# K and Q feature matmuls as batches of four in two row groups of the array, with two numerator banks

### Which function is being tuned?

```python
# x: (8, 8192, 1024); 16 heads of 64; 256 features
xn = layernorm(x)
q, k, v = (xn @ W + b, split into heads, for Wq, Wk, Wv)
q_prime = exp(einsum('bnhd,df->bnhf', q, wq_feat))
k_prime = exp(einsum('bnhd,df->bnhf', k, wk_feat))
D_inv = 1 / (einsum('bnhf,bhf->bnh', q_prime, k_prime.sum(axis=1)) + 1e-6)
context = einsum('bnhf,bnhd->bhfd', k_prime, v)
attn = einsum('bnhf,bhfd,bnh->bnhd', q_prime, context, D_inv) @ Wproj + bproj
ffn = xn @ W.T + b + (xn @ V_r) @ C.T          # rank 32
out = x + attn + ffn
```

### Which lines change?

- `wkbd` and `wqz` become `wk2` and `wq2`: the same 64-row weights twice, in partitions 0 to 63 and 64 to 127.
- `k_features` and `q_features` make the four banks of a pair of heads at once, every fourth step, each matmul over 64 rows (K: 8 of 256 columns, Q: 4 of 512), with the two row groups in turn and in different banks. A batch waits until all four banks of the one before have been read.
- Q has four feature banks instead of three, the numerators two instead of three. The reciprocal of the denominators (exp of minus ln) is made per head on 64 partitions instead of per pair on 128, and `y_out` runs per head.
- Tile 2: its statistics are taken in one go at step 0 of stage 1, its mean row comes at step 4 instead of 9, and the loads of tile 3 are issued ahead of the rows of tile 2 instead of behind them.

```diff
-        wqz = cstb[:, 512:1024]
+        wk2 = cstb[:, 0:256]
+        wq2 = cstb[:, 512:768]
         idn = cstb[:, 1024:1152]
         xb = [sb(f"xb{i}", [128, NC, T], F32) for i in range(2)]
...
-        QF = banks[2:5]
-        NUM = banks[5:8]
+        QF = banks[2:6]
+        NUM = banks[6:8]
...
+            def next_loads(t):
+                if t + 1 < NT:
+                    sp.wait_ge(v_st, t - 1)
+                    token_rows(t + 1)
+                    if t == 2:
+                        sp.wait_ge(a_px, 8)
+                    else:
+                        sp.wait_ge(v_xn, xn_count(t - 1, 7))
+                    x_tile(t + 1)
             for t in range(2, NT):
+                if t == 2:
+                    next_loads(t)
                 sp.wait_ge(v_rr, t - 1)
                 sp.dma_start(d_rows[t].rearrange("k (p j) -> p k j", p=128),
...
                 sp.dma_start(rb[:, 2 * (t % 2):2 * (t % 2) + 2, :],
                              d_rows[t:t + 1, :, :].to_broadcast([128, 2, T])).then_inc(
                     rb_in[t % 2], 16)
-                if t + 1 < NT:
-                    sp.wait_ge(v_st, t - 1)
-                    token_rows(t + 1)
-                    if t == 2:
-                        sp.wait_ge(a_px, 8)
-                    else:
-                        sp.wait_ge(v_xn, xn_count(t - 1, 7))
-                    x_tile(t + 1)
+                if t > 2:
+                    next_loads(t)
...
         def tensor_program(pe):
-            def k_feature(n):
-                s, p, tc = n // 32, (n % 32) // 4, n % 4
-                if tc == 0:
-                    pe.wait_ge(a_kt, 8 * s + p + 1)
-                if n >= 4:
-                    pe.wait_ge(a_kp, n - 3)
-                if n == 0:
+            def k_features(P):
+                s, p = P // 8, P % 8
+                pe.wait_ge(a_kt, P + 1)
+                if P >= 1:
+                    pe.wait_ge(a_kp, 4 * P)
+                if P == 0:
                     pe.wait_ge(v_xn, xn_count(1, 7))
                     pe.wait_ge(a_xn, 4)
-                pe.matmul(KF[n % 4][:], kt[s % 2][:, p, 128 * tc:128 * (tc + 1)], wkbd,
-                          start=True, stop=True).then_inc(p_kf, 1)
+                for tc in range(4):
+                    for hh in range(2):
+                        mm = pe.matmul(KF[2 * hh + tc // 2][:, 256 * (tc % 2):256 * (tc % 2 + 1)],
+                                       kt[s % 2][64 * hh:64 * hh + 64, p, 128 * tc:128 * (tc + 1)],
+                                       wk2[64 * hh:64 * hh + 64, :], start=True, stop=True)
+                        if tc % 2 == 1:
+                            mm.then_inc(p_kf, 1)
...
-                if j < 2:
-                    pe.wait_ge(a_kp, 4 * P + 2 * j + 2)
+                pe.wait_ge(a_kp, 4 * P + j + 1)
                 hh = j // 2
                 for tc in (2 * (j % 2), 2 * (j % 2) + 1):
                     mm = pe.matmul(CX[P % 2][:, 256 * hh:256 * (hh + 1)],
                                    vaug[s % 2][:, tc, 2 * p + hh, :],
-                                   kp[(4 * P + tc) % 8][:, 256 * hh:256 * (hh + 1)],
+                                   kp[(4 * P + j) % 8][:, 256 * (tc % 2):256 * (tc % 2 + 1)],
                                    start=(tc == 0), stop=(tc == 3))
...
+                    if s >= 1 and i % 4 == 0:
+                        k_features(n // 4)
                     kv_matmuls(s, i // 2, i % 2)
                     if n >= 4:
...
                 mm.then_inc(p_dn, 1)
-            def q_feature(m):
-                s, h, fc = m // 32, (m % 32) // 2, m % 2
-                if m % 4 == 0:
-                    pe.wait_ge(v_dn, (h // 2 + 1) if s == 0 else dense_base(s - 1) + h // 2 + 1)
-                if m >= 3:
-                    pe.wait_ge(a_qp, m - 2)
-                pe.matmul(QF[m % 3][:], wqz[:, 256 * (h % 2) + 128 * fc:
-                                            256 * (h % 2) + 128 * (fc + 1)],
-                          kt[s % 2][:, h // 2, :], start=True, stop=True).then_inc(p_qf, 1)
+            def q_features(P):
+                s, p = P // 8, P % 8
+                pe.wait_ge(v_dn, (p + 1) if s == 0 else dense_base(s - 1) + p + 1)
+                if P >= 1:
+                    pe.wait_ge(a_qp, 4 * P)
+                for fc in range(2):
+                    for hh in range(2):
+                        pe.matmul(QF[2 * hh + fc][:],
+                                  wq2[64 * hh:64 * hh + 64, 128 * fc:128 * (fc + 1)],
+                                  kt[s % 2][64 * hh:64 * hh + 64, p, :],
+                                  start=True, stop=True).then_inc(p_qf, 1)
             def numerator(m):
                 H, fc = m // 2, m % 2
                 h = H % 16
-                if fc == 0 and H >= 3:
-                    pe.wait_ge(v_y, H - 2)
+                if fc == 0 and H >= 2:
+                    pe.wait_ge(v_y, H - 1)
                 pe.wait_ge(a_qp, m + 1)
-                mm = pe.matmul(NUM[H % 3][:],
+                mm = pe.matmul(NUM[H % 2][:],
                                ctxF[:, 256 * h + 128 * fc:256 * h + 128 * (fc + 1)],
                                kp[m % 8][:], start=(fc == 0), stop=(fc == 1))
...
-                        q_feature(m)
+                        if u % 4 == 0:
+                            q_features(m // 4)
                         for k in range(dense_before(s, u), dense_before(s, u + 1)):
                             dense(s, k)
...
                     if s == 1:
-                        if i < 8:
-                            stats(2, i)
-                        if i == 8:
+                        if i == 0:
+                            for k in range(8):
+                                stats(2, k)
                             moments(2)
-                        if i == 9:
+                        if i == 4:
                             mean_row(2)
                         if 15 <= i < 31 and i % 2 == 1:
...
             def y_out(H):
                 t, h = H // 16, H % 16
                 sl = slice(64 * (h % 2), 64 * (h % 2) + 64)
-                if h % 2 == 0:
-                    ve.wait_ge(a_R, H // 2 + 1)
+                ve.wait_ge(a_R, H + 1)
                 if h == 0:
                     if t == 0:
                         ve.wait_ge(p_cx, 32 * NT)
                     if t >= 2:
                         ve.wait_ge(p_dn, dense_base(t))
-                ve.tensor_mul(yT[t % 2][sl, h // 2, :], NUM[H % 3][sl, :],
+                ve.tensor_mul(yT[t % 2][sl, h // 2, :], NUM[H % 2][sl, :],
                               rb[sl, 2 + (H // 2) % 2, :]).then_inc(v_y, 1)
...
-                    H = 16 * s + u // 2 - 4
-                    if u % 2 == 0 and H >= 0 and H % 2 == 0 and H < 16 * NT:
-                        y_out(H)
-                        y_out(H + 1)
+                    P = 8 * s + u // 4
+                    if u % 4 == 0 and 2 <= P < 8 * NT + 2:
+                        y_out(2 * (P - 2) + 1)
+                    if u % 4 == 2 and 1 <= P < 8 * NT + 1:
+                        y_out(2 * (P - 1))
...
             def k_exp(n):
-                P, tc = n // 4, n % 4
-                ac.wait_ge(p_kf, n + 1)
+                ac.wait_ge(p_kf, 4 * (n // 4) + (1, 3, 3, 4)[n % 4])
                 if n >= 8:
-                    ac.wait_ge(p_cx, 4 * P - 5 + tc // 2)
+                    ac.wait_ge(p_cx, n - 7)
                 ac.activation(kp[n % 8][:], KF[n % 4][:], AF.Exp).then_inc(a_kp, 1)
...
-                        if i == 9:
+                        if i == 3:
                             inv_std(2)
                         if i == 31:
...
-                ac.wait_ge(p_qf, m + 1)
+                ac.wait_ge(p_qf, 4 * (m // 4) + (1, 3, 3, 4)[m % 4])
                 if m < 8:
                     if m == 0:
                         ac.wait_ge(p_cx, 32 * NT)
                 else:
                     ac.wait_ge(p_num, (m - 8) // 2 + 1)
-                ac.activation(kp[m % 8][:], QF[m % 3][:], AF.Exp).then_inc(a_qp, 1)
-            def den_ln(H):
+                ac.activation(kp[m % 8][:], QF[m % 4][:], AF.Exp).then_inc(a_qp, 1)
+            def inv_den(H):
                 o = 64 * (H % 2)
                 ac.wait_ge(p_num, H + 1)
-                if H >= 4 and H % 2 == 0:
-                    ac.wait_ge(a_R, H // 2 - 1)
-                ac.activation(rb[o:o + 64, (H // 2) % 2, :], NUM[H % 3][64 - o:128 - o, :],
+                if H >= 4:
+                    ac.wait_ge(a_R, H - 3)
+                ac.activation(rb[o:o + 64, (H // 2) % 2, :], NUM[H % 2][64 - o:128 - o, :],
                               AF.Ln, bias=1e-6).then_inc(a_ln, 1)
-                if H % 2 == 1:
-                    ac.wait_ge(a_ln, H + 1)
-                    if H >= 5:
-                        ac.wait_ge(v_y, H - 3)
-                    ac.activation(rb[:, 2 + (H // 2) % 2, :], rb[:, (H // 2) % 2, :],
-                                  AF.Exp, scale=-1.0).then_inc(a_R, 1)
```

(35 more changed lines are left out.)

### Where does the old version spend its time?

The page is one execution under the profiler, slowest core; times in us unless marked ns, Lnnn a source line. Parts: engine busy times, 40 slices in busy tenths (PEclk is TensorE's granted clock), DMA queues, the critical chain, the costliest instruction groups (busy, mean ns, idle before and its releaser), DMA issues.

```text
span 1640.1 us, 26724 instructions; the slowest of 8 cores (1633.6 to 1640.1 us)
## 1 busy us (share of the span) xinstructions
PE 1577.5 (96%) x7792; PEld 760.9 (46%) x7792; DVE 804.1 (49%) x1389; ACT 925.9 (56%) x1593; POOL 63.9 (4%) x82
## 2 busy tenths in 40 slices
PE   5877999999999999998999999999999999999998
PEld 2443555555555555543444444444444444444443
DVE  4465666666666665245443444344434443444332
ACT  4433555555555555546655555555555555555571
POOL 2000000000000000000000000000000000000000
PEclk9889999999999999999999999999999999999999
DMA  9867444444444443235032233133313331332121
GB/s 174 199 158 177 145 142 142 142 143 142 142 142 142 142 142 108 67 72 154 19 111 63 99 110 116 54 108 110 115 53 107 105 117 51 110 110 97 46 97 64
DMA packets 71830, 185.98 MB, mean 113 GB/s; under 512 B 8432, under 2 KB 16624, under 8 KB 69904
## 3 DMA queue, kind: packets, MB, share of 16 engines
q1 hardware_dynamic: 43408, 108.09, 21.0%
q0 software_dynamic: 28288, 76.19, 17.8%
HBM read 142.95 MB, written 50.39 MB: 118 GB/s over the span
## 4 chain that ended last, share of the span: by engine, by line
PE 93%; DMA 3%; DVE 2%; ACT 1%; issue 1%; DVEq 0%; ACTq 0%; SPq 0%
PE ps L533 13%; PE ps L528 13%; PE ps L399 13%; PE ps L444 13%; PE ps L392 13%; PE ps L504 7%; PE ps L492 7%; PE ps L366 7%; PE ps L346 6%; DMA rows_scratch<-rr 1%; DMA xtok<-x_rows 1%; DMA rb<-rows_scratch 1%; DVE stat L649 1%; ACT kp L865 0%; PE ps L470 0%
## 5 line engine op out<-in xcount | busy, mean ns | idle before, releaser
L804 ACT ACTIVATE kp<-ps 128x512 bf16<-128x512 f32 x512 | 305.0, 596 | 288.8 <-PE ps L346 288.7
L865 ACT ACTIVATE kp<-ps 128x512 bf16<-128x512 f32 x512 | 301.1, 593 | 110.3 <-PE ps L492 91.8
L747 DVE TENSOR_TENSOR vaug<-ps,rb 64x512 bf16<-64x512 f32 x256 | 176.3, 689 | 217.1 <-ACT rb L881 213.1
L399 PE MATMUL ps<-W,xn 128*128 128x512 bf16 x1024 | 263.8, 383 | 11.4 <-DVE vaug L615 11.4
L875 ACT ACTIVATE rb<-ps 64x512 f32<-64x512 f32 x256 | 151.7, 592 | 209.0 <-PE ps L504 208.4
L392 PE MATMUL ps<-xn,W 128*128 128x512 bf16 x1024 | 263.7, 383 | 0.4 <-DVE xn L666 0.4
L533 PE MATMUL ps<-vaug,W 128*128 128x512 bf16 x1024 | 261.5, 379 | 1.4 <-DVE vaug L747 1.4
L366 PE MATMUL ps<-kp,vaug 128*128 128x256 bf16 x1024 | 196.1, 274 | 8.6 <-DVE ctxacc L630 8.5
L770 DVE SCALAR_TENSOR_TENSOR ctxacc<-ps,bsum_sb,xb 128x512 f32<-128x512 f32 x128 | 96.1, 751 | 217.0 <-PE ps L533 215.7
L504 PE MATMUL ps<-kp,xtok 128*128 128x512 bf16 x512 | 193.5, 379 | 7.8 <-ACT kp L865 5.6
L346 PE MATMUL ps<-cstb_sb,kt 128*128 128x512 bf16 x512 | 194.8, 381 | 0.0
(11 more groups left out here) (60 smaller groups left out, 1027.2 us busy)
## 6 DMA issues: line engine op xcount, KB each, us to landing
xb<-xT POOLq DMA_DIRECT2D x16, 2048.0 KB, 16.0
outT<-ctxacc SPq DMA_DIRECT2D x128, 256.0 KB, 2.0
xtok<-x_rows SPq DMA_DIRECT2D x14, 2048.0 KB, 13.0
xb<-xT SPq DMA_DIRECT2D x28, 1024.0 KB, 18.3
xn_scratch<-xn POOLq DMA_DIRECT2D x32, 512.0 KB, 5.5
xn<-xn_scratch POOLq DMA_DIRECT2D x8, 1024.0 KB, 11.0
vaug<-xn_scratch POOLq DMA_DIRECT2D x8, 1024.0 KB, 12.3
rb<-rows_scratch SPq DMA_DIRECT2D x14, 512.0 KB, 6.6
```

The lines of the kernel that those rows point to most:

```text
L399: mm = pe.matmul(A[g % 2][:], xnb[s % 2][:, dc, 128 * tc:128 * (tc + 1)], W2[:, dc, 512 * vh:512 * (vh + 1)], start=(dc == 0), stop=(dc == 7))
L747: ve.tensor_mul(yT[t % 2][sl, h // 2, :], NUM[H % 3][sl, :], rb[sl, 2 + (H // 2) % 2, :]).then_inc(v_y, 1)
L804: ac.activation(kp[n % 8][:], KF[n % 4][:], AF.Exp).then_inc(a_kp, 1)
L865: ac.activation(kp[m % 8][:], QF[m % 3][:], AF.Exp).then_inc(a_qp, 1)
```

### How fast was the old version?

| | |
|---|---|
| time, median of 3 | 1641.8 us (1641.74 to 1661.94) |
| the profiled execution: its time, and the span of its slowest core | 1641.67 us, 1640.1 us |
| TensorE (PE) busy | 1577.5 us, 96% |
| VectorE (DVE) busy | 804.1 us, 49% |
| ScalarE (ACT) busy | 925.9 us, 56% |
| the chain that ended last | PE 93%, DMA 3%, DVE 2%, ACT 1%, issue 1% |
| ScalarE and VectorE busy from 1208 to 1263 us (second half) | 32.50 us and 23.03 us of 55 |
| VectorE busy from 300 to 341.5 us (first half) | 26.92 us of 41.5 |

### Did it help?

The edit saved 2.4% of the run time.

The changed kernel takes 1603.6 us (median of 4, 1601.4 to 1607.0) against 1642.5 us before on the same chip: a ratio of 0.976, with a 95% interval of 0.9726 to 0.9794. The profiled execution took 1607.0 us; its slowest core has a span of 1605.5 us.

What follows compares the result with a forecast made beforehand. TensorE was taken to bound both halves, busy for 96% of the span. Batches gain 92 us less 51 for shape changes, leaving 41; the start loses 4: 1641.8 - 41 + 4 = 1605 us, between 1578 and 1636.

Steps and rivals of the forecast that it cites:

- The change of shape: Around each of 256 feature batches: going into the other array shape and back costs 0.20 us, 51 us in all.
- The reason given: At the borders of a batch: in and out cost 0.20 us, as the weights are not loaded ahead.
- A batch of 0.50 us: K and Q feature matmuls: a batch of four falls from 0.86 to 0.50 us, gaining 92 us over 256 batches.
- a late start of the second group: Within a feature batch: the second row group starts late, so 0.50 us is taken instead of 0.43.
- Other engines keep room: Second half: ScalarE, busy for 59% of a stretch, can take the split exponential's 128 x about 0.6 us over 880 us.
- the step on the banks: Numerators in the second half: two banks should do, with over a microsecond of slack.
- The start: Tile 2's broadcast rows: 4 MB of loads ahead in one queue, statistics some 5 us earlier; 4 us lost.
- The sum: Whole kernel: 1641.8 us, less 41 for the batches, plus 4 for the start, gives 1605 us.

### Why was the prediction right, and where its steps missed?

The forecast was 1605 us, within 1578 to 1636, with "faster by over 2%" the likeliest; the kernel took 1603.6 us, 2.4% less than before.

**The main cause.** The matmuls of two row groups run at the same time: from the start of a K batch to that of the next matmul 0.54 us pass, and 0.88 us with full rows. With the same batches, but every matmul over full rows, and nothing else altered, the kernel took 1652.7 us; with row groups, on the same chip and with the matmuls of one group all ahead of those of the other, 1604.8 us. The 48 us between them are the whole gain and more: the rest of the change costs 8 us, since the kernel before took 1644.7 us there. So it was not the batching that brought it.

**The change of shape, forecast from one round of the old trace.** The old kernel's 32-row matmuls between 128-row ones gave 0.20 us for the way in and out together, and the forecast charged that to each of 256 batches. This held: with the second head's features left out and full rows kept, so that the columns in a row are as many but the shape never changes (half of the weight loads and signals are left out with them), the kernel took 1558.4 us, and its steady tiles were shorter by 0.21 us per batch. The border eats half of the gain: a batch saves 0.43 us by the overlap and pays 0.21 us.

The reason given, weights that are not loaded ahead, is seen in the kernel before, in the weight loads of the round that was read:

```profile
739.74 0.09 PEld L470 LDWEIGHTS ps<-low_sb 32*128 32x128 bf16 x1 [0.32 <-issue]
740.06 0.11 PEld L366 LDWEIGHTS ps<-kp,vaug 128*128 128x128 bf16 x2 [0.23 <-issue]
740.19 0.10 PEld L346 LDWEIGHTS ps<-cstb_sb,kt 128*128 128x128 bf16 x1
```

The loads on the way into the 32-row matmul and out of it begin 0.01 us ahead of their matmuls (739.75 and 740.07), that of a 128-row matmul behind another 0.10 us ahead (740.29). In the changed kernel the loads at both borders of a batch begin with their matmuls too, to within 0.01 us, while over full rows they begin 0.10 us ahead. The gap at the border is 0.09 us between the last 128-row matmul's 0.22 us and the first of the batch, and about as much after it, while the full-row batch has no gap under the same waits. That the late load is all of the cost is not shown: no run separates it from whatever else a border may cost, and what is measured is the whole, 0.20 to 0.21 us.

**A batch of 0.50 us: the size was off.** It was allowed 0.07 us for a late start of the second group, an estimate of the author's that no row of the kernel before shows. Its matmuls start 3 to 4 ns after the first group's, and the batch takes 0.43 us. So a batch saved 0.22 us and not 0.16, and 256 of them would have been 55 us, not 41.

**"Other engines keep room": this step failed.** It was read from a stretch in the middle of the second half (ScalarE busy for 59%), and the split exponential was spread over 880 us. In the first tile of the second half, which has 64 projection matmuls where a steady tile has 192, ScalarE and not TensorE sets the pace. It has a period of 4.87 us per pair there, 4.10 before, and the tile went from 35.3 to 39.7 us. It took 39.6 us over full rows too, where each batch costs TensorE 0.22 us more, and 39.6 us again with one head's features left out, where each costs 0.21 us less: TensorE's work there does not matter. With that exponential cut to 8 columns in this tile and the last, the tile took 34.4 us, with the two numerator banks untouched, so that the step on the banks, which said that two should do, is not what failed. So the profile's name for the wait, `y_out` of VectorE, stands at the end of a chain whose pace is ScalarE's. The last two tiles and the end saved nothing either (+0.4 us where 3.5 was due as gain). There the forecast had no term for the clock. All eight cores have a granted clock of 0.50 for 6.8 us at the first steps of the last tile, which have no projection or FFN matmuls, and for 3.4 us where TensorE idles again near the end; no core of the kernel before does so. The second stretch goes with about 2 us: in three kernels with the row groups and the full exponential, the four cores without it took 126.3 to 126.5 us for the last two tiles and the end, and those with it 127.8 to 128.7. With one head's features left out it does not: the one core with such a stretch took 124.9 us there, cores without it 124.8 to 125.1. The first costs about 2 us by an estimate, half of the 4.7 us that the matmuls took in it from 1525.3 us on. No run was made that keeps the clock up there.

**The start: right in kind and nearly in size.** The forecast took 4 us off for 4 MB of loads ahead of a 4 KB write in one queue. Up to the fifth tile of the first half the changed kernel came out even on the core compared, though its three rounds of K features should have saved 5 us, so about 5 us were lost. With only that order put back, that tile starts 6.8 us earlier (median of the cores, 206.3 against 213.1 us), and the kernel took 1599.9 us instead of 1603.6 to 1604.8. The write takes 2.5 us there, and 17.7 us behind the loads.

**The sum.** 55 us of steady gain, less 5 at the start, 6 in the first tile of the second half (4.3 longer where 1.8 was due as gain) and 4 in the last two tiles (0.4 longer where 3.5 was due), is 40 us; the same core before and after shows 40.1. So the forecast of 37 us was near by luck in part: a batch rated too dear (14 us) and two overlooked stretches (10 us) cancelled. On three of the eight cores the section of the 32-row matmuls between the two halves also ran at a granted clock of 0.50 for 17.1 us and took 48.8 to 49.5 us instead of 44.5 to 44.7, which is why the slowest cores end at 1602.6 to 1605.5 us and the others at 1595.2 to 1600.0. No core of the kernel before, and none of the run with full rows, has more than 3.4 us at that clock there; with short exponentials two cores had 27.3 us. Why it comes on some cores and not on others stays open; no run was made for it.

### What carries over to other kernels?

Try small contractions in two row groups with banks of their own: here a batch ran at twice the pace, 0.43 us instead of 0.86. But the entry into the other shape and the way back cost 0.21 us here, about as much as 512 columns (0.22 us): gather many such matmuls, and count the borders (here the border eats half of what the overlap saves). Read the room on an engine from the stretch where the others have least work, not from an average: ScalarE was busy for 59% of a stretch in the middle of the second half, and for 35.1 us of 39.0 in its first tile. Put small transfers that something waits for ahead of large ones in the same queue: a write of 4 KB took 17.7 us behind the loads and 2.5 us ahead of them.

### What did the runs show of the hardware?

- The order of the two row groups in the program did not matter for the time. With all matmuls of one group ahead of all of the other, a batch of eight still took 0.55 us and their starts came in pairs 13 ns apart; the kernel took 1604.8 us, where 1670 was expected of a start in the order of the program. By these starts a matmul of the second group did not wait for those of the first that stand ahead of it. The signals do fit the order of the program: the second of four came at 0.62 us, after the first group's end, where it came at 0.44 us with the groups in turn.
- Changing the shape of the array and back cost 0.20 us with one 32-row matmul and 0.21 us with a batch over 64 rows, about half of it each way for the batch (0.09 us ahead of it).
- A write of 4 KB took 17.7 us behind 4 MB of loads of its own queue, 2.5 to 3.0 us with none of them ahead of it.
- An exponential of 512 columns took 0.63 us over 64 partitions and over 128; of 8 columns over 64 partitions, 0.20 us.
